# Long filter of a recurrent layer: token tiles as the stationary operand on four column groups, with the triangular solve beside it in 16-column blocks

### What does this kernel compute?

```python
def _fir_conv(x, filt):                       # filt: (H, DV, 64) for the long filter
    b, l, h, d = x.shape
    K = filt.shape[-1]
    xf = jnp.pad(x.reshape(b, l, h * d).transpose(0, 2, 1), ((0, 0), (0, 0), (K - 1, 0)))
    w = filt.reshape(h * d, 1, K)
    y = jax.lax.conv_general_dilated(xf, w, (1,), 'VALID', dimension_numbers=('NCH', 'OIH', 'NCH'), feature_group_count=h * d)
    return y.transpose(0, 2, 1).reshape(b, l, h, d)
...
M = jnp.where(strict_lower, jnp.einsum('bhncd,bhnmd->bhncm', kbc, kc), 0.0)
T = jax.scipy.linalg.solve_triangular(eye + M, jnp.broadcast_to(eye, M.shape), lower=True, unit_diagonal=True)
u = T @ vc
w = T @ kbc
...
local_long = _fir_conv(v_direct, fir_long_w)
```

### What does the change do?

The operands of the filter's matmuls trade places: the 32 token tiles of a channel become the stationary operand (32 columns, in one of four column groups of the array, so that four channels lie side by side) and the band moves (128 and then 64 columns). The result lies with tiles on the partitions and time along the row, so ACT copies it to SBUF, PE turns it back with two 128 x 128 transposes a group, and ACT copies it a second time to its place. The reversed tiles are stored with the batch innermost, the empty slots are cleared by DVE and no longer computed (8 matmuls and copies instead of 10). The bands of a group are one contiguous row for each partition, in three buffers instead of two. For rows from 17 on the solve works in two column blocks: the first 16 rows over all columns, and the later rows over the columns from 16 on, which leaves out products with zero; the multiplies of both blocks are issued together, and then their sums.

```diff
+    W = P + KL
+    R = 3
...
+        turn_ps = [ctx.enter_context(nc.psum_tensor(f"l_turn_ps{i}", [P, 512], F32)) for i in range(2)]
...
-        cuts = B * (NB + 1) * P // 512
-        piece = lambda ap, i: ap[:, i * 4:(i + 1) * 4, :].rearrange("p t c -> p (t c)")
-        band = [sb(f"band{i}", [P, per, P + KL]) for i in range(2)]
+        cuts = B
+        slots = back[:, :, :].rearrange("p (t b) c -> p t b c", b=B)
+        band = [sb(f"band{i}", [P, per * W]) for i in range(R)]
+        chan = [sb(f"chan{i}", [P, 2, P]) for i in range(2)]
...
-        taps = bass.AP(d["fir_long"].tensor, 0, [[per * 3 * P, n], [1, P], [3 * P, per], [1, P + KL]])
+        taps = bass.AP(d["fir_long"].tensor, 0, [[per * W, n], [1, P], [1, per * W]])
+        lanes = [slice(g * CH, (g + 1) * CH) for g in range(4)]
...
             for j in range(n):
-                after(sp, done, j - 1)
-                sp.dma_start(band[j % 2][:, :, :], taps[j, :, :, :]).then_inc(band_in[j % 2], 16)
+                after(sp, done, j - R + 1)
+                sp.dma_start(band[j % R][:, :], taps[j, :, :]).then_inc(band_in[j % R], 16)
...
+            def turn(j):
+                pe.wait_ge(chan_ready, j + 1)
+                after(pe, ready, j - 1)
+                for g in range(2):
+                    last = nc.tensor.transpose(turn_ps[j % 2][:, g * P:(g + 1) * P], chan[j % 2][:, g, :], st["ident"][:, :])
+                last.then_inc(turned, 1)
+
             for j in range(n):
-                s = j % 2
-                pe.wait_ge(band_in[s], 16 * (j // 2) + 16)
-                after(pe, ready, j - 1)
-                for k in range(per):
-                    c = j * per + k
-                    out = ps[s][:, k * NT:(k + 1) * NT]
-                    nc.tensor.matmul(out, band[s][:, k, 0:P], tiles[:, :, 1:NB + 1, c], start=True, stop=False,
-                                     skip_group_check=True)
-                    last = nc.tensor.matmul(out[0:KL, :], band[s][:, k, P:P + KL], tiles[:, :, 0:NB, c],
-                                            start=False, stop=True, skip_group_check=True)
+                pe.wait_ge(band_in[j % R], 16 * (j // R) + 16)
+                after(pe, chan_ready, j - 1)
+                for g in range(2):
+                    for k, rows in enumerate(lanes):
+                        c, at = j * per + g * 4 + k, (g * 4 + k) * W
+                        nc.tensor.matmul(ps[j % 2][rows, g * P:(g + 1) * P], back[:, B:(NB + 1) * B, c], band[j % R][:, at:at + P],
+                                         start=True, stop=False, skip_group_check=True)
+                    for k, rows in enumerate(lanes):
+                        c, at = j * per + g * 4 + k, (g * 4 + k) * W
+                        last = nc.tensor.matmul(ps[j % 2][rows, g * P:g * P + KL], back[:, 0:NB * B, c], band[j % R][:, at + P:at + W],
+                                                start=False, stop=True, skip_group_check=True)
                 last.then_inc(done, 1)
+                if j:
+                    turn(j - 1)
                 if j < turns:
                     (bal.turn_max, bal.spread_max, bal.sum_columns)[j % 3](pe, k_ps, j // 3)
+            turn(n - 1)
...
+            def keep(j):
+                a.wait_ge(turned, j + 1)
+                nc.scalar.copy(st["long"][:, :, j * per:(j + 1) * per].rearrange("p (b t) c -> p t b c", t=NB),
+                               turn_ps[j % 2][:, 0:per * NT].rearrange("p (c t b) -> p t b c", t=NB, b=B)).then_inc(ready, 1)
...
                 a.wait_ge(done, j + 1)
-                nc.scalar.copy(st["long"][:, :, j * per:(j + 1) * per],
-                               ps[j % 2][:, 0:per * NT].rearrange("p (c t) -> p t c", t=NT)).then_inc(ready, 1)
+                after(a, turned, j - 1)
+                nc.scalar.copy(chan[j % 2][:, :, :], ps[j % 2][:, 0:2 * P].rearrange("p (g x) -> p g x", g=2)).then_inc(chan_ready, 1)
+                if j:
+                    keep(j - 1)
...
-            work = lambda i: i * i + 40
+            half = CH // 2
+            work = lambda i: (i * i if i <= half else half * i + (i - half) ** 2) + 40
...
+            def parts(i):
+
+                if i <= half:
+                    return [(slice(0, i), slice(0, i), i, i)]
+                return [(slice(0, half), slice(0, i), half, i), (slice(half, i), slice(half, i), i - half, i - half)]
+
+            nc.vector.memset(back[:, 0:B, :], 0.0).then_inc(blank_ready, 1)
...
-                row = bc(m[:, :, i, 0:i], i, 2)
-                step(nc.vector.tensor_tensor(prod[:, :, 0:i, 0:i], inv[:, :, 0:i, 0:i], row, ALU.mult))
-                last = nc.vector.tensor_reduce(inv[:, :, 0:i, i], prod[:, :, 0:i, 0:i], AX.X, ALU.add)
+                for rows, cols, r, _c in parts(i):
+                    last = nc.vector.tensor_tensor(prod[:, :, rows, cols], inv[:, :, rows, cols],
+                                                   bc(m[:, :, i, cols], r, 2), ALU.mult)
+                step(last)
+                for rows, cols, r, _c in parts(i):
+                    last = nc.vector.tensor_reduce(inv[:, :, rows, i], prod[:, :, rows, cols], AX.X, ALU.add)
                 if i < CH - 1:
                     step(last)
...
-    taps = np.zeros((P, 3 * P), np.float32)
-    taps[:, P - 1:P - 1 + KL] = l("fir_long_w").reshape(P, KL)[:, ::-1]
+    taps = np.zeros((P + 1, P + KL), np.float32)
+    taps[:P, P - 1:P - 1 + KL] = l("fir_long_w").reshape(P, KL)[:, ::-1]
```

More of the change, by code:

```diff
@@ L1984, in filter_and_solve @@
         back = sb("back", [P, B * (NB + 1), P])
-        cuts = B * (NB + 1) * P // 512
-        piece = lambda ap, i: ap[:, i * 4:(i + 1) * 4, :].rearrange("p t c -> p (t c)")
-        band = [sb(f"band{i}", [P, per, P + KL]) for i in range(2)]
+        cuts = B
+        slots = back[:, :, :].rearrange("p (t b) c -> p t b c", b=B)
+        band = [sb(f"band{i}", [P, per * W]) for i in range(R)]
+        chan = [sb(f"chan{i}", [P, 2, P]) for i in range(2)]
         m, inv = (sb(name, [P, NB, CH, CH]) for name in ("m", "inv"))
         prod = st["s1"][:, :, :].rearrange("p n e -> p (n e)").rearrange("p (c m j) -> p c m j", c=NB, j=CH)
-        flip_in, back_done, back_ready = sem("flip_in"), sem("back_done"), sem("back_ready")
-        band_in = [sem(f"band_in{i}") for i in range(2)]
-        done, ready = sem("done"), sem("ready")
+        flip_in, back_done, back_ready, blank_ready = (sem(x) for x in ("flip_in", "back_done", "back_ready", "blank_ready"))
+        band_in = [sem(f"band_in{i}") for i in range(R)]
+        done, chan_ready, turned, ready = sem("done"), sem("chan_ready"), sem("turned"), sem("ready")
         m_in, stored, dve, inv_ready = sem("m_in"), sem("stored"), sem("dve_steps"), sem("inv_ready")
-        taps = bass.AP(d["fir_long"].tensor, 0, [[per * 3 * P, n], [1, P], [3 * P, per], [1, P + KL]])
+        taps = bass.AP(d["fir_long"].tensor, 0, [[per * W, n], [1, P], [1, per * W]])
+        lanes = [slice(g * CH, (g + 1) * CH) for g in range(4)]
         turns = 3 * TURNS_EARLY
@@ L2015, in _ @@
                     pe.wait_ge(back_ready, i - 1)
-                nc.tensor.matmul(ps[i % 2][:, :], flip[:, :], piece(st["vd"], i), start=True, stop=True).then_inc(back_done, 1)
+                nc.tensor.matmul(ps[i % 2][:, :], flip[:, :],
+                                 st["vd"][:, i * (NB + 1) + 1:(i + 1) * (NB + 1), :].rearrange("p t c -> p (t c)"),
+                                 start=True, stop=True).then_inc(back_done, 1)
             pe.wait_ge(back_ready, cuts)
-            tiles = back[:, :, :].rearrange("p (b t) c -> p b t c", t=NB + 1)
@@ L2019, in _ @@
-            for j in range(n):
-                s = j % 2
-                pe.wait_ge(band_in[s], 16 * (j // 2) + 16)
-                after(pe, ready, j - 1)
-                for k in range(per):
-                    c = j * per + k
-                    out = ps[s][:, k * NT:(k + 1) * NT]
-                    nc.tensor.matmul(out, band[s][:, k, 0:P], tiles[:, :, 1:NB + 1, c], start=True, stop=False,
-                                     skip_group_check=True)
-                    last = nc.tensor.matmul(out[0:KL, :], band[s][:, k, P:P + KL], tiles[:, :, 0:NB, c],
-                                            start=False, stop=True, skip_group_check=True)
+            pe.wait_ge(blank_ready, 1)
@@ L2036, in _ @@
             for i in range(cuts):
                 a.wait_ge(back_done, i + 1)
-                nc.scalar.copy(piece(back, i), ps[i % 2][:, :]).then_inc(back_ready, 1)
+                nc.scalar.copy(slots[:, 1:, i, :], ps[i % 2][:, :].rearrange("p (t c) -> p t c", c=P)).then_inc(back_ready, 1)
             for j in range(n):
@@ L2044, in _ @@
                 a.wait_ge(done, j + 1)
-                nc.scalar.copy(st["long"][:, :, j * per:(j + 1) * per],
-                               ps[j % 2][:, 0:per * NT].rearrange("p (c t) -> p t c", t=NT)).then_inc(ready, 1)
+                after(a, turned, j - 1)
```

(4 more changed lines are left out.)

### Where does the old version spend its time?

How to read it: one execution, slowest core, us unless ns; L and a number is a source line. 1 busy time by engine, 2 the same in 40 slices (tenths; PEclk the granted TensorE clock), 3 DMA queues, 4 the chain that set the end, 5 groups by cost and what they waited for, 6 DMA issues and landing times. The chain is left out here.

```text
span 2813.9 us, 44220 instructions
## 1 busy us (share of the span) xinstructions
PE 2130.0 (76%) x15617; PEld 1369.8 (49%) x15617; DVE 1809.8 (64%) x3589; ACT 1188.4 (42%) x2623; POOL 1000.5 (36%) x1227
## 2 busy tenths in 40 slices
PE   5488888899999999997756823768966638759990
PEld 3244444455555555554435712436754524438880
DVE  8788876667667666763744444897976649933333
ACT  3266656456556555654312322441023325533330
POOL 4612120455555555552573474000000016733330
PEclk8699999899999999998558955895555557869995
DMA  3312120943144140000116833234332211225543
GB/s 114 107 25 45 26 47 14 254 154 112 58 154 154 35 135 5 1 1 1 34 52 207 251 90 85 64 90 136 90 112 66 64 47 36 48 80 184 183 149 93
DMA packets 223076, 253.25 MB, mean 90 GB/s; under 512 B 80134, under 2 KB 202154, under 8 KB 221514
## 3 DMA queue, kind: packets, MB, share of 16 engines
q1 hardware_dynamic: 188170, 201.69, 24.4%
q0 software_dynamic: 15008, 34.31, 4.2%
q10 hardware_dynamic: 19680, 14.42, 1.6%
HBM read 193.03 MB, written 125.41 MB: 113 GB/s over the span
## 5 line engine op out<-in xcount | busy, mean ns | idle before, releaser
L1104 ACT ACTIVATE a_p<-a_s_ps,a_nmax 128x512 f32<-128x512 f32 (+3 forms) x512 | 267.3, 548 | 98.1 <-DVE a_nmax L1018 98.1
L1018 DVE TENSOR_REDUCE a_nmax<-a_s_ps 128x2 f32<-128x1024 f32 (+3 forms) x256 | 204.9, 822 | 138.4 <-PE a_s_ps L919 133.2
L1076 POOL TENSOR_SCALAR a_p<-a_p,a_rden 128x512 f32<-128x512 f32 (+3 forms) x512 | 263.8, 535 | 13.2 <-DVE a_rden L1025 13.1
L696 DVE TENSOR_REDUCE a_shift<-a_s_ps 128x2 f32<-128x1024 f32 (+3 forms) x256 | 202.2, 820 | 52.8 <-PE a_s_ps L603 50.8
L1115 ACT COPY a_e<-a_pt_ps 128x1024 f32<-128x1024 f32 (+3 forms) x256 | 174.8, 715 | 110.1 <-PE a_pt_ps L932 110.1
L761 ACT ACTIVATE a_e<-a_s_ps 128x1024 f32<-128x1024 f32 (+1 forms) x192 | 166.2, 885 | 108.1 <-PE a_s_ps L603 107.9
L932 PEld LDWEIGHTS a_pt_ps<-ident,a_p 128*128 128x128 f32 x1280 | 146.5, 141 | 126.6 <-issue 66.3
L914 PE MATMUL a_s_ps<-a_kT,a_qT 64*128 64x512 f32 (+3 forms) x1024 | 191.5, 470 | 7.3 <-ACT a_p L1104 2.5
L932 PE MATMUL a_pt_ps<-ident,a_p 128*128 128x128 f32 x1280 | 173.0, 274 | 17.6 <-ACT a_e L1115 17.6
L3105 DVE TENSOR_TENSOR f_act<-f_silu,f_gu 128x256 f32<-128x256 f32 x156 | 65.8, 422 | 168.9 <-ACT f_silu L3084 168.7
L1069 POOL TENSOR_TENSOR a_qT<-a_t 128x512 f32<-128x512 f32 x64 | 81.3, 1271 | 230.8 <-DVE a_t L1011 166.0
(11 more groups left out here) (501 smaller groups left out, 5175.5 us busy)
## 6 DMA issues: line engine op xcount, KB each, us to landing
f_w<-in_wgud SPq DMA_DIRECT2D x39, 768.0 KB, 4.4
l_band<-in_fir_long SPq DMA_DIRECT2D x16, 768.0 KB, 4.5
x_w<-in_w POOLq DMA_DIRECT2D x78, 128.5 KB, 3.8
x_xr<-x_d SPq DMA_DIRECT2D x78, 128.0 KB, 3.9
y_d<-x_yr ACTq DMA_DIRECT2D x78, 128.0 KB, 3.9
parts_d<-p_parts SPq DMA_DIRECT2D x16, 384.0 KB, 2.5
a_qs<-parts_d SPq DMA_DIRECT2D x96, 64.0 KB
a_ks<-parts_d SPq DMA_DIRECT2D x96, 64.0 KB
```

Source lines behind the costliest of these rows:

```text
L696: last = nc.vector.tensor_reduce(shift[n % 2][:, i, :], bank_of("q", g)[:, :, c:c + (i + 1) * P], AX.X, ALU.max, negate=True)
L1018: last = nc.vector.tensor_reduce(nmax[g % 4][:, 2 * at:2 * at + 2], s_ps[g % 2][:, :, c:c + width(i)], AX.X, ALU.max, negate=True)
L1076: last = nc.gpsimd.tensor_scalar(piece, piece, rden[g % 4][:, 2 * at + h:2 * at + h + 1], 1.0, ALU.mult, ALU.mult)
L1104: last = nc.scalar.activation(p[g % 4][:, h, c:c + width(i)], s_ps[g % 2][:, h, c:c + width(i)], ACT.Exp, bias=nmax[g % 4][:, col], accum_ ...
```

### How long did it take before?

| what | value |
|---|---|
| time, median of 3 runs | 2813.31 us (2807.66 to 2823.85) |
| span of the profiled execution | 2813.9 us |
| PE busy, share of the span | 2130.0 us, 76% |
| DVE busy | 1809.8 us, 64% |
| ACT busy | 1188.4 us, 42% |
| GpSimd busy | 1000.5 us, 36% |
| window 1930 to 2058 us: PE, weight loads, DVE, ACT busy | 120.82, 104.08, 119.35, 12.43 of 128 us |
| the same window: granted TensorE clock | 0.51 |

### What happened to the run time?

The kernel needs nearly the same time, 0.29% less.

The median went from 2813.22 to 2803.70 us (6 runs each); the ratio is 0.9971, with a 95% interval of 0.9958 to 0.9983, which is about 8 us by the ratio. The profiled execution spans 2802.1 us. Much of the rest of the program takes a few us more or less from one execution to the next (from the end of the changed stage to the end of the program the traces of this study show 747 to 752 us, in code that is the same in all of them), so the length of the stage itself is the sharper measure: from DVE's first instruction in it to the first load of the next stage. Before it is 1916.22 to 2061.73, 145.5 us; after, 1916.62 to 2053.68, 137.1 us. That is 8.4 us less.

The account below looks back on a forecast made before the run. The prediction took VectorE's solve to bound the stage as long as TensorE keeps up. Its terms, -16.0 + 3.0 + 0.4 - 1.0 = -13.6 us, gave 2800 us, range 2789 to 2813.

Parts of the forecast that it names:

- faster or the same nearly even at half a per cent: Whole kernel: the predicted gain sits at the half-per-cent line, so "faster" and "same" are nearly equally likely.
- The solve sets the end: End of the stage: VectorE's last sum, its store and a 7.1 us wait set it; TensorE's last matmul ends inside.
- 16.0 us of elements off: Solve rows above 16: multiplies and sums each drop 7,680 elements at 1.04 ns, taking off 16.0 us.
- 3.0 us of instructions on: Solve in two blocks: thirty more VectorE instructions at 0.10 us each add 3.0 us.
- The price of an element: VectorE's solve instructions: 1.04 ns an element from 1,024 to 3,844 elements, with about 0.15 us fixed.
- About 1 us less of waiting for TensorE: VectorE's waits for TensorE's small matmuls in the stage should shrink by about 1 us.
- 0.4 us for clearing the blanks: VectorE clearing the blank slots: under 1.2 us, partly inside the wait for the system's load, taken as 0.4 us.
- TensorE keeps up: Filter on TensorE: it fits beside the shortened solve once overlap saves a little; with four lanes at once it has slack.
- 0.81 a channel: Filter on TensorE: two passes over 128 and over 64 columns take 0.81 us, without overlap of column groups, loads hidden.
- The rival: Filter lanes one after another with exposed loads: 1.32 us a channel, TensorE ends near 2112, kernel about 2865 us; no chance given.
- a load of 32 columns: Filter's weight loads on TensorE: about 0.13 us each for 32 columns, four of them 0.51 us.
- The second copy on ScalarE: ScalarE's second copy of the filter result: hidden, since ScalarE is 10% busy.

### Why was the prediction right in its total, and where a step of it failed?

The kernel got 0.3% faster (ratio 0.9971, 0.9958 to 0.9983). The changed stage, from VectorE's first instruction in it to the first load of the next stage, went from 145.5 to 137.1 us. The prediction was 13.6 us less, 2800 us with a range of 2789 to 2813, and faster or the same nearly even at half a per cent; 2803.70 us lies inside, and the 0.3% fall short of the half per cent. The total lies inside because the range was 24 us wide, and not because every term held: the multiplies of the solve missed their share by 6.2 us, the other terms together made 1.0 us of that good, and the stage fell 5.2 us short of the 13.6.

**The main cause.** The column blocks of the triangular solve bring the whole gain. With the blocks alone, and the filter left as it was, the stage took 135.6 us and the kernel 2803.87 us, ratio 0.9964 (0.9951 to 0.9976). With the new filter alone it was slower, 1.0022 (1.0012 to 1.0031). On top of the blocks the new filter does two things that cancel: it ends the 6.5 us in which VectorE waits for TensorE's small matmuls (parts of the Sinkhorn iterations that VectorE works between the rows of the solve) behind the long groups of the old filter, and its own dense groups slow VectorE's multiplies by 6.7 us (47.9 us, against 41.2 with the old filter).

- **The solve sets the end: right.** The last sum is followed by the store and, 7.1 us after its issue, by the next stage, before and after (2054.65 to 2061.73, and 2046.57 to 2053.68). 

- **16.0 us of elements off, 3.0 us of instructions on: right for the sums, wrong for the multiplies. This is the step that failed.** Half of the net 13.0 us was to come from each. The sums fell from 48.2 to 41.4 us, 6.8 us. The multiplies fell from 48.2 to 47.9 us. The price of an element was taken from rows of the kernel before, and the prediction took it over unchanged: what the new filter on TensorE does to VectorE's own instructions was put at nothing, without a reason. The price does hold for the work as such: with the old filter, or with the stationary columns laid differently, the 46 multiplies of the solve in blocks took 41.2 us. The 30 extra instructions were even cheaper than taken: 7,680 elements at 1.04 ns are 8.0 us, the undisturbed sums fell by 7.1, so the 15 extra sums cost 0.06 us each, not 0.10.

- **What stood in its place.** The 32 stationary columns of a channel lay 512 bytes apart, and a group loads them for 8 channels, 32 loads, within 1.5 us. Beside 12 of the 16 groups a multiply was stretched, by 0.4 to 0.9 us: over 1,216 elements to 2.15 us, where it took 1.40 beside the old filter. With the columns side by side the multiplies took 41.2 us, the stage 130.1 us and the ratio was 0.9942 (0.9926 to 0.9959). With the step at 516 or 576 bytes they took 41.2 us too (one execution each), so neither distance nor density is enough: of the four steps tried only that of 512 bytes does it. The step alone is not enough either. With nearly all the filter's matmuls left out the stage took 131.4 us, no less, and the single loads left in 14 of the groups, still 512 bytes from column to column, stretched nothing. The old filter reads the same tiles with steps of 512 and 1,024 bytes, as its moving operand, and the multiplies beside it took 41.2 us.

- **About 1 us less of waiting for TensorE, 0.4 us for clearing the blanks: right in sign, both too small.** The 2.4 us wait for a small matmul went altogether, and the first multiply starts 1.1 us later after VectorE's first instruction than before (8.33 against 7.24 us). Together with the sums and multiplies this makes the 8.4 us: -6.8 - 0.3 - 2.4 + 1.1.

- **TensorE keeps up: right, with much more room than the prediction had.** A group of 8 channels takes 1.5 us at much the same granted clock (0.52 over the stage, 0.51 before, mostly the lower level of 1.2 GHz), 0.19 us a channel, where 0.92 was measured before. The prediction had 0.81 a channel without any overlap of the column groups of the array, which would be 6.5 us for the 8 channels, more than four times what was measured. So the four column groups run at once. The Trainium skill, "TensorE: Matmul & The Clock Gate", in Part 3 on packing small matmuls, says that small matmuls that are addressed to separate tiles of the array run concurrently; the trace agrees. The rival, the column groups one after another with exposed loads (2865 us), was out by a factor of seven per channel. One price in it was too low all the same: a load of 32 columns was put at 0.13 us and had medians of 0.20 and 0.18. The 32 loads of a group add up to 6.1 us by these medians and fit into 1.5 us, so they overlap, and the price did not matter. The second copy on ScalarE was hidden, as predicted: ScalarE was busy for 15 of 112 us, and its last copy ended 4.8 us before the next stage.

- **What the prediction did not see: the old filter would have kept up as well.** TensorE's end near 2058 us looked like a limit just behind the solve. It was partly TensorE waiting for VectorE, 7.0 us in all: beside the shorter solve the old filter ran without a gap (121.0 of 121 us busy) and ended at 2049 us of its trace, inside the wait for the store (2043.9 to 2051.0). A filter whose matmuls take TensorE about a fifth of the time was therefore worth only the waits behind it, 5.5 us of stage (135.6 to 130.1), and only once its loads no longer disturb VectorE.

Open is where the loads and VectorE's instructions collide. Four of the 16 groups, the second, third, fourth and eighth, left the multiplies beside them alone, and they are the same four with the solve of before and with the column blocks (beside the eighth stood the multiply over 2,116 elements, 2.35 us, and that over 1,408, 1.61 us). The second did stretch a sum over 256 elements, from 0.42 to 0.69 us. So it seems to go with the group, and a group differs from the next by the channels that it loads; whether the place of its columns within the 512 bytes decides was not tried.

### What carries over to other kernels?

Split a two-part change in your head and ask for each part what the stage does with that part alone: here one part brought the whole gain, and the other only paid for itself. When the same elements go through two kinds of instruction, compare them after the change: here the sums fell as reckoned and the multiplies did not, and the reason was a disturbance from the engine beside them, not a wrong price. And when a stationary operand is gathered with a step, try a padded step early: a little padding was worth as much here as a new layout (stage 130.1 us with either).

### What did the runs show of the hardware that was not expected?

TensorE's weight loads can slow a VectorE instruction that reads from SBUF, the memory that both read their operands from. Thirty-two columns 512 bytes apart, loaded in dense groups, stretched the multiplies of this stage from 41.2 to 47.9 us in all, a single one by up to 0.9 us (256 elements, 1.34 instead of 0.42 us). Most of what was stretched reads two operands, but not all: with the new filter and the solve of before, a sum over 144 elements, which reads one, took 1.24 us instead of 0.30. The loads themselves grew from a median of 154 to 202 ns for the 128-column matmuls; those for the 64-column matmuls had a median of 177 ns either way. At 4, 516 and 576 bytes the multiplies took 41.2 us. The Trainium skill, "SBUF — State Buffer", in the section "Who interferes with whom", says that only the port pair that VectorE and GpSimd share causes contention. GpSimd was not busy in this stretch (0.00 us), so the trace does not agree, and the measurement decides.
